# A second neighbour sum with 28 gathered tiles in plain batches, and one-hot rows with columns innermost

### What does this kernel compute?

```python
# second layer: deg = 2 * 200000 / 12500 = 32
nbrs = nbr[order].reshape(N, deg)
def _layer(h, nbrs, Wr, Wi, br, bi, tr, ti, ebr, ebi):
    h = _crelu(h @ W.T + b)
    w = _evolution_row(deg, tr, ti)
    out = w[0] * h
    for k in range(deg):
        out = out + w[1 + k] * h[nbrs[:, k]]
    return out + (ebr + 1j * ebi).astype(jnp.complex64)
h = _layer(h, nbrs, W1r, ...)      # the first sum
h = _layer(h, nbrs, W2r, ...)      # the second sum
# fourth layer
deg_out = jax.ops.segment_sum(ones_e, src, num_segments=n)
norm_src = jax.lax.rsqrt(jnp.maximum(deg_out, 1.0))
```

### What was edited?

The second sum has 28 gathered tiles and 70 dense ones, of which 12 build their counts. Its gathers add nothing on the way: eight plain gathers fill a batch of eight rows for each node, three batches have room, and VectorE reduces each batch to one row and adds the four batch sums of a tile. The place of each batch's reduction in the loop comes from the table of ends.

In the degree count and in the low digits of the counts, the one-hot rows lie with the column (or group) innermost, so that both inputs and the output step by one element; two wider copies of the row of numbers (`iota_wide`, `iota_quad`) serve as the second input. TensorE reads the one-hot rows with a step of 8 (or 4) elements. ScalarE builds the low digits of one group in four in place of three in five.

The step data are loaded back in three parts in place of two, since the batches lie in their room; attention waits for the counts that fit.

```diff
-SECOND = 21
+SECOND = 28
-ACCS, LANES, SECOND_LANES = 4, 4, 3
+ACCS, LANES = 4, 4
+BATCH, BATCH_SLOTS = 8, 3
+BATCHES = DEG // BATCH
...
-    for j in range(SECOND):
-        time = (j + 2) * total // (SECOND + 2)
+    for i in range(SECOND * BATCHES):
+        time = (i + 2) * total // (SECOND * BATCHES + 3)
         early = min(time // SECOND_SLOT, ROUND)
-        ends.append((early + (time - early * SECOND_SLOT) // FIRST_SLOT, DENSE2 + j))
-    return spread(ends)
+        at = early + (time - early * SECOND_SLOT) // FIRST_SLOT
+        batches[at] = i
+        if i % BATCHES == BATCHES - 1:
+            ends.append((at + 1, DENSE2 + i // BATCHES))
+    return *spread(ends), batches
...
     def far(i):
 
-        return i % 5 in (0, 2, 4)
+        return i % 4 == 0
...
                 e.tensor_tensor(to[:, s, :, :],
-                                of[:, cols].rearrange("p (c o) -> p c o", o=1).to_broadcast(
-                                    [LOAD_PARTS, HIST_COLS, width]),
-                                iota_half[0:LOAD_PARTS, 0:width].rearrange("p (o w) -> p o w", o=1).to_broadcast(
-                                    [LOAD_PARTS, HIST_COLS, width]), ALU.is_equal).then_inc(made)
+                                of[:, cols].rearrange("p (o c) -> p o c", o=1).to_broadcast(
+                                    [LOAD_PARTS, width, HIST_COLS]),
+                                iota_wide[0:LOAD_PARTS, 0:width, :], ALU.is_equal).then_inc(made)
...
-                m = e.matmul(hist, low_store[:, s, c, :], high_store[:, s, c, :], start=(i == c == 0),
+                m = e.matmul(hist, low_store[:, s, :, c], high_store[:, s, :, c], start=(i == c == 0),
...
                 low_hot[c % 2],
-                low_code[t % 2][:, g:g + HOT_GROUPS].rearrange("p (c o) -> p c o", o=1).to_broadcast([P, HOT_GROUPS, P]),
-                iota_half[:, :].rearrange("p (o w) -> p o w", o=1).to_broadcast([P, HOT_GROUPS, P]),
+                low_code[t % 2][:, g:g + HOT_GROUPS].rearrange("p (o c) -> p o c", o=1).to_broadcast([P, P, HOT_GROUPS]),
+                iota_quad[:, :, :],
                 ALU.is_equal).then_inc(lows_made)
...
-        for lane, j, r, _ in lane_rounds(SECOND, SECOND_LANES):
-            if r:
-                e.wait_ge(*lane_landed("second", SECOND_LANES, j, r - 1))
-            elif j >= SECOND_LANES:
-                e.wait_ge(dense_added, ADDS * (PLACE2[DENSE2 + j - SECOND_LANES] + 1))
-            for a in range(ACCS):
-                at = (r * ACCS + a) * GATHERED + BUILT + j
-                e.indirect_dma_start(next_lanes[:, lane, a * D:(a + 1) * D], None, next_rows,
-                                     bass.IndirectOffsetOnAxis(gather_idx[:, at:at + 1], 0), bounds_check=None,
-                                     compute_op=ALU.add if r else ALU.bypass).then_inc(
-                    lane_landed("second", SECOND_LANES, j, r)[0], 16)
+        e.wait_ge(steps_back, 16)
+        for i in range(SECOND * BATCHES):
+            j, g = divmod(i, BATCHES)
+            if i >= BATCH_SLOTS:
+                e.wait_ge(batch_summed, i - BATCH_SLOTS + 1)
+            for r in range(BATCH):
+                at = (g * BATCH + r) * GATHERED + GATHERED - SECOND + j
+                e.indirect_dma_start(batch_rows[:, i % BATCH_SLOTS, r, :], None, next_rows,
+                                     bass.IndirectOffsetOnAxis(gather_idx[:, at:at + 1], 0),
+                                     bounds_check=None).then_inc(rings.landed("second", i)[0], 16)
+
+    def batch_vector(e, i):
+
+        j, g = divmod(i, BATCHES)
+        to = batch_sum if g else tile_sums[j % 2]
+        if g > 1:
+            e.wait_ge(batch_added, (BATCHES - 1) * j + g - 1)
+        if g == 0 and j >= 2:
+            e.wait_ge(dense_added, ADDED[PLACE2[DENSE2 + j - 2] + 1])
+        e.wait_ge(*rings.landed("second", i))
+        e.tensor_reduce(to, batch_rows[:, i % BATCH_SLOTS, :, :].rearrange("p r c -> p c r"), AX.X,
+                        ALU.add).then_inc(batch_summed)
+        if g:
+            e.wait_ge(batch_summed, i + 1)
+            e.tensor_tensor(tile_sums[j % 2], tile_sums[j % 2], batch_sum, ALU.add).then_inc(batch_added)
 
     def window2_vector(e):
         for now in range(SECOND_END):
...
+            if now in BATCH_AT:
+                batch_vector(e, BATCH_AT[now])
```

More of the change, by code:

```diff
@@ L220, in end2_table @@
 def end2_table():
-    ends = [(GROUPS * (t + 1) + 1, t) for t in range(DENSE2)]
+    ends, batches = [(GROUPS * (t + 1) + 1, t) for t in range(DENSE2)], {}
     total = SECOND_SLOT * ROUND + FIRST_SLOT * BUILT * GROUPS
-    for j in range(SECOND):
-        time = (j + 2) * total // (SECOND + 2)
+    for i in range(SECOND * BATCHES):
+        time = (i + 2) * total // (SECOND * BATCHES + 3)
         early = min(time // SECOND_SLOT, ROUND)
-        ends.append((early + (time - early * SECOND_SLOT) // FIRST_SLOT, DENSE2 + j))
-    return spread(ends)
+        at = early + (time - early * SECOND_SLOT) // FIRST_SLOT
[3 more added lines that the diff above has]
+    return *spread(ends), batches
 ORDER, BEGINS = end_table()
@@ L234 @@
 FIRST_END = BEGINS[-1] + END_HOPS
-ORDER2, BEGINS2 = end2_table()
+ORDER2, BEGINS2, BATCH_AT = end2_table()
 STARTS2 = {at: q for q, at in enumerate(BEGINS2)}
@@ L269, in program @@
     iota_half = sb("iota_half", [P, P], BF16)
+    iota_quad = sb("iota_quad", [P, P, HOT_GROUPS], BF16)
     wide_few = sb("wide_few", [P, FEW_SLOTS, 2 * D])
@@ L352, in program @@
     low_hot = [onehot[:, 4 + 2 * i:6 + 2 * i, :].rearrange("p s e -> p (s e)").bitcast(BF16).rearrange(
-        "p (g e) -> p g e", e=P) for i in range(2)]
+        "p (e g) -> p e g", g=HOT_GROUPS) for i in range(2)]
     high_hot = [[a_[:, i * HOT_GROUPS * GROUP_COLS // 2:(i + 1) * HOT_GROUPS * GROUP_COLS // 2].bitcast(
@@ L384, in program @@
     rings = Rings(gathered, (("mean", GATHER_SLOTS, [1] * STEPS), ("first", LANES, [ACCS] * GATHERED * LAPS),
-                             ("second", SECOND_LANES, [ACCS] * SECOND * LAPS),
+                             ("second", BATCH_SLOTS, [BATCH] * SECOND * BATCHES),
                              ("attention", ATTENTION_SLOTS // DRAWN,
@@ L443, in program @@
     dense_added = sem("dense_tile_added")
+    batch_summed = sem("gathered_batch_summed")
+    batch_added = sem("gathered_batch_added")
     rel_steps = Tally(sem("relation_score_steps"))
@@ L527, in program @@
     high_store, low_store = (keys[0][0:LOAD_PARTS, at:at + HIST_SLOTS * HIST_COLS * w // 2].bitcast(BF16).rearrange(
-        "p (s c w) -> p s c w", s=HIST_SLOTS, c=HIST_COLS) for at, w in ((0, NODE_TILES), (2 * LANE // 4, P)))
+        "p (s w c) -> p s w c", s=HIST_SLOTS, c=HIST_COLS) for at, w in ((0, NODE_TILES), (2 * LANE // 4, P)))
     hist = pass_bank[0][:, 0:NODE_TILES]
+    iota_wide = acc[:, 60 * P:60 * P + P * HIST_COLS // 2].bitcast(BF16).rearrange("p (w c) -> p w c", c=HIST_COLS)
     edge_rows_sb = [acc[:, i * 3 * P:(i + 1) * 3 * P].bitcast(I32) for i in range(2)]
@@ L586, in hist_scalar @@
                     at = i * HIST_COLS + c
-                    e.activation(to[:, c, :], iota_half[0:LOAD_PARTS, :], ACT.Abs, bias=low_digit[:, at:at + 1],
+                    e.activation(to[:, :, c], iota_half[0:LOAD_PARTS, :], ACT.Abs, bias=low_digit[:, at:at + 1],
                                  scale=-1.0).then_inc(hist_far)
@@ L674, in prep_vector_program @@
         own().tensor_copy(ident_half[:, :], ident[:, :]).then_inc(n.sem, n.up())
+        own().tensor_copy(iota_wide[:, :, :], iota_half[:, :].rearrange("p (w o) -> p w o", o=1).to_broadcast(
+            [P, P, HIST_COLS])).then_inc(n.sem, n.up())
+        own().tensor_copy(iota_quad[:, :, :], iota_half[:, :].rearrange("p (w o) -> p w o", o=1).to_broadcast(
+            [P, P, HOT_GROUPS])).then_inc(n.sem, n.up())
         own().tensor_copy(j_row, s_int).then_inc(n.sem, n.up())
@@ L1353, in count_tensor @@
         e.wait_ge(highs_made, b + 1)
-        e.matmul(count_bank[b % 4][:, 0:GROUP_COLS], low_hot[c % 2][:, i, :], high_hot[b >= ROUND][c % 2][:, i, :],
+        e.matmul(count_bank[b % 4][:, 0:GROUP_COLS], low_hot[c % 2][:, :, i], high_hot[b >= ROUND][c % 2][:, i, :],
                  start=True, stop=True).then_inc(built)
@@ L1661, in end_part @@
         return end_bank[0][:, (t % 2) * 2 * P:(t % 2) * 2 * P + columns]
-    ADDS = 3
+    ADDS = [3 if t < DENSE2 else 1 for t in ORDER2]
+    ADDED = list(itertools.accumulate(ADDS, initial=0))
     DENSE_ALL = 2 * DENSE + DENSE2
-    next_lanes = step_data[:, 2 * STEP_COLS:2 * STEP_COLS + SECOND_LANES * ACCS * D].rearrange(
-        "p (l c) -> p l c", c=ACCS * D)
+    batch_rows = step_data[:, STEP_COLS:STEP_COLS + BATCH_SLOTS * BATCH * D].rearrange(
+        "p (s r c) -> p s r c", s=BATCH_SLOTS, r=BATCH)
+    batch_sum, tile_sums = gather_ring[:, GATHER_WORDS - 3 * D:GATHER_WORDS - 2 * D], [
+        gather_ring[:, GATHER_WORDS - (2 - i) * D:GATHER_WORDS - (1 - i) * D] for i in range(2)]
     def second_gpsimd(e):
```

(27 more changed lines are left out.)

### Where does the old version spend its time?

How to read it: one execution, slowest core, us unless ns; L and a number is a source line. 1 busy time by engine, 2 the same in 40 slices (tenths; PEclk the granted TensorE clock), 3 DMA queues, 4 the chain that set the end, 5 groups by cost and what they waited for, 6 DMA issues and landing times.

```text
span 10582.5 us, 182727 instructions
## 1 busy us (share of the span) xinstructions
PE 8145.7 (77%) x41951; PEld 6369.2 (60%) x41951; DVE 7527.7 (71%) x24609; ACT 6254.2 (59%) x18928; POOL 7348.7 (69%) x7060
## 2 busy tenths in 40 slices
PE   3344555555788889898889999988888888848987
PEld 2233444444466667676777877766666666636665
DVE  5678655665866767565663444778888888889999
ACT  6977777777866666311110001768888888856665
POOL 0066777777178888888838888846666666639995
PEclk9999655555899999999999999975555555557776
DMA  2021222222588888999977777322222222210000
GB/s 49 1 73 47 52 53 53 53 53 53 175 219 202 215 216 207 253 264 244 249 238 227 231 229 196 48 60 50 50 49 50 49 49 50 49 40 1 1 1 25
DMA packets 655988, 1170.53 MB, mean 111 GB/s; under 512 B 140942, under 2 KB 565074, under 8 KB 632158
## 3 DMA queue, kind: packets, MB, share of 16 engines
q0 software_dynamic: 363536, 437.35, 22.0%
q10 hardware_dynamic: 25344, 574.83, 14.2%
q1 hardware_dynamic: 266062, 146.67, 5.4%
HBM read 885.82 MB, written 278.99 MB: 110 GB/s over the span
## 4 chain that ended last, share of the span: by engine, by line
POOL 33%; PE 21%; DVE 17%; issue 13%; ACT 11%; DVEq 3%; DMA 2%; SPq 1%; ACTq 0%; POOLq 0%
POOL step_data L1407 12%; POOL onehot L2110 9%; PE bank L1368 7%; POOL step_data L1679 7%; POOL gather_ring L1407 4%; PE bank_tile L1965 3%; DVE keys L1054 2%; ACT keys L587 2%; ACT onehot L983 2%; PE bank L994 2%; DVE keys L1063 2%; ACT onehot L981 2%; PE bank_tile L1975 2%; DVE arena L1027 2%; DVE keys L1945 1%
## 5 line engine op out<-in xcount | busy, mean ns | idle before, releaser
L969 POOL DMA_INDIRECT gather_ring<-mean_rows,step_data x1660 | 1593.8, 960 | 950.6 <-DVE arena L766 396.9
L994 PE MATMUL bank<-gather_ring,onehot 128*128 128x130 f32 x3320 | 1041.8, 460 | 1057.5 <-DVE arena L1027 725.4
L1368 PE MATMUL bank<-arena 128*128 128x384 bf16 x9506 | 1799.2, 329 | 26.4 <-DMA arena<-split_out 24.4
L1368 PE MATMUL bank<-arena,keys 128*128 128x384 bf16 x9408 | 1791.4, 330 | 9.3 <-DMA arena<-split_im 9.3
L1407 POOL DMA_INDIRECT step_data<-hidden,window_idx x960 | 1548.7, 1613 | 318.1 <-issue 291.5
L994 PEld LDWEIGHTS bank<-gather_ring,onehot 128*128 128x128 f32 x3320 | 806.4, 307 | 1282.1 <-issue 884.0
L1368 PEld LDWEIGHTS bank<-arena 128*128 128x128 bf16 x9506 | 1308.1, 138 | 329.9 <-issue 43.4
L1368 PEld LDWEIGHTS bank<-arena,keys 128*128 128x128 bf16 x9408 | 1294.1, 138 | 318.0 <-issue 34.3
L1679 POOL DMA_INDIRECT step_data<-next_rows,window_idx x672 | 1120.0, 1667 | 343.8 <-issue 314.2
L1889 POOL DMA_INDIRECT gather_ring<-attention_rows,step_data x834 | 787.0, 944 | 498.2 <-PE bank_tile L1965 232.7
L1889 POOL DMA_INDIRECT keys<-attention_rows,step_data x826 | 779.1, 943 | 385.4 <-PE bank_tile L1965 236.7
(11 more groups left out here) (348 smaller groups left out, 20189.0 us busy)
## 6 DMA issues: line engine op xcount, KB each, us to landing
keys<-count_rows ACTq DMA_DIRECT2D x56, 3136.0 KB
arena<-count_rows ACTq DMA_DIRECT2D x56, 3136.0 KB
count_rows<-arena ACTq DMA_DIRECT2D x29, 3136.0 KB
count_rows<-keys ACTq DMA_DIRECT2D x29, 3136.0 KB
gather_ring<-mean_rows,step_data POOLq DMA_INDIRECT x1660, 2.5
step_data<-hidden,window_idx POOLq DMA_INDIRECT x960
gather_ring<-attention_rows,step_data POOLq DMA_INDIRECT x834
keys<-attention_rows,step_data POOLq DMA_INDIRECT x826
```

Of the source, the lines that this page charges most:

```text
L969: e.indirect_dma_start(ring_at(rings.slot(name, i), SUM_COLS, SUMS - 1), None, rows, bass.IndirectOffsetOnAxis(src_idx[:, i:i + 1], 0), bo ...
L994: e.matmul(pass_bank[i % N_SUM_BANKS][:, 0:SUMS], onehot[:, i % STEP_SLOTS, :], ring_at(rings.slot(name, i), SUM_COLS, SUMS), start=True, ...
L1368: m = e.matmul(pass_bank[n % 2][:, 0:SPLIT_COLS], counts[t % 2][:, :, h], split[:, h, :], start=(h == 0), stop=(h == NODE_TILES - 1))
```

### How long did it take before?

| what | value |
|---|---|
| time, median of 3 runs | 10578.17 us (10574.7 to 10587.33) |
| the profiled execution's own time | 10584.2 us |
| its span | 10582.5 us |
| busy PE / DVE / ACT / POOL | 77% / 71% / 59% / 69% |
| degree count | about 60 to 515 us |
| first sum | about 2900 to 5515 us |
| second sum, first to last gather | 5536.9 to 6887.5 us |
| dense matmuls of both sums (L1368) | 18914 |
| gathers of the first / second sum | 1280 / 672 |

### Did it help?

Faster: a run takes 1.7% less time than it did.

The changed kernel takes 10402.49 us (median of 8 runs, 10395.17 to 10410.11), the kernel before in the same comparison 10580.01 us (10573.01 to 10587.33): a ratio of 0.9833, 95% interval 0.9822 to 0.9844, so about 178 us less. The forecast was 10270 us, 310 us less.

The account below looks back on a forecast made before the run. The degree count was taken as paced by ScalarE, the second sum as held by GpSimd's gathers and TensorE together. Sum: 10578 - 140 (degree count) - 170 (second sum), about 10270 us, range 10170 to 10420.

Parts of the forecast that it names:

- 170 us there: Second sum (5537 to 6990 us), held by GpSimd's gathers and TensorE together: both engines allow a stretch about 170 us shorter.
- 140 us for the degree count: Degree count (about 60 to 515 us): likelier case, faster VectorE rows, pace shared at about 310 us, 140 us saved.
- Both engines allow a shorter stretch: Second sum: TensorE loses 150 us of matmuls, 896 plain gathers need 963 to 1305 us, so about 170 us shorter.
- gathers that stay dear: Second sum, way to the other side: 896 plain gathers need 1950 us, kernel about 11000 us; slower by over 0.2%: 0.08.
- A plain gather takes 945 ns, with some 0.5 us of idle beside: Second sum, GpSimd: 896 plain gathers need 963 us at the least, 1305 with today's idle, most expected to stay.
- TensorE's 80 us of idle: Second sum: seven tiles fewer take away 150 us of matmuls and at most the 80 us idle beside.
- The sums of eight rows: Second sum: VectorE's 112 batch sums, about 1.2 us each by element rate, fit into its idle time.
- Two bf16 operands with unit steps run near twice as fast on VectorE: Degree count: VectorE's 200 high and 150 low groups take about 190 us, against 365 us at today's mean of 1042 ns.
- ScalarE builds 50 groups, 212 us: Degree count after the change: ScalarE builds 50 groups in 212 us, where it built 118 of 200 before.
- 50 at the worst: Degree count, less likely case: VectorE stays at today's mean of 1042 ns and paces at about 400 us; 50 us saved.
- The first sum gains nothing: First sum: it keeps its gathers, so faster low digits there gain nothing.

### Why was the prediction right in direction and too large?

The main cause of the gain is the second sum: seven tiles moved from TensorE to gathers that had become cheap enough to carry them. TensorE's busy time from the first gather of that sum to attention's fell from 1380 to 1235 us, and the stretch from 1460 to 1312 us, 148 of some 180 us saved (131 to 148 us over the executions of this second sum). The prediction had 170 us there, with the same reason. It had 140 us for the degree count, which gave 25. The measured 10402 us lie in the stated range, 10170 to 10420 us, by 18 us only, and 17 us came from the first sum, which was put at nothing: that the range held owes something to luck.

- "Both engines allow a shorter stretch" held, and needs both halves of the change. With plain gathers and the old 21 tiles the stretch was 1407.5 us, with TensorE busy 97% of it; with 28 tiles and the old adding gathers it was 1808.8 us, with TensorE idle for 524 us and the kernel at 10942.15 us, near the 11000 us that the prediction gave for gathers that stay dear. Together they gave 1312 us.
- "A plain gather takes 945 ns, with some 0.5 us of idle beside", 1305 us for 896, came near for the wrong sizes: from first to last they ran 1268 us, 1.42 us each, against 2.01 us of an old one. One took 1.10 us on average and the idle between two was 0.32 us. The 0.51 us of idle read from the kernel before were too many, since 344 us were divided among the gathers of which 111 us lie ahead of the first; the two misses cancel. That some of TensorE's 80 us of idle would go too did not come true: 77 us are left. VectorE waits 141.6 us in order for rows to land, and TensorE 53.9 us for VectorE's end of a tile.
- The sums of eight rows were put at 1.2 us by their elements; they take 1.96 us. VectorE is busy 834 of 1312 us there and GpSimd waited only 16.6 us for a slot that a sum has to free, so this cost little.
- "Two bf16 operands with unit steps run near twice as fast on VectorE" held: 971 to 566 ns and 1218 to 685 ns for the two sizes, 1.7 to 1.8 times. This agrees with the Trainium skill's page "VectorE: DVE Perf Modes", section "What auto-detection actually checks", by which two-source operations reach a doubled rate where every tensor is 16-bit with a step of one.
- The step that failed is "ScalarE builds 50 groups, 212 us", at the 385 ns an activation that it took before, and with it TensorE's matmuls at their old pace: the price of a step in the rows was put at nothing, with no reason given. (The sum was too high by its own rows: 118 groups in 422 us are 3.6 us each, since activations overlap, so 179 us for 50.) ScalarE took 301 us for 49 groups. The degree count was to give 140 us or 50 at the worst, and gave 25. The new order of the rows serves VectorE, but two other engines touch the same bytes, and both now step by eight bf16 elements, 16 bytes. ScalarE's eight activations that write with this step take 4.99 us in place of 2.43 us, and TensorE's matmuls that read with it 5.96 us for 32 in place of 2.77 us, which is what 32 take in a kernel that reads without a step at the same granted clock, 0.50. Both lie in one loop: ScalarE's rows, TensorE's sum of them, and the slot that ScalarE may then fill again, 7.97 us for four groups.

With ScalarE's rows alone written (and read) side by side, the kernel took 10324.24 us (ratio 0.9751 to the kernel before, where the change had 0.9833); with TensorE's reads alone made contiguous 10365.87 us (0.9789); with both 10265.30 us (0.9696), and the mean sum, which follows the degree count, then began at 368.0 us in place of 513.2. In the last two TensorE reads VectorE's rows in another order than they are written in, so the counts are not the degrees: these two show what a step costs and are not kernels to use. So the two stepped accesses cost 145 us in this stage, more than the 115 us that it missed: without them it gives 170 us. The share of groups that ScalarE builds changed together with the order of the rows, and no run takes these two apart.

The Trainium skill's page "SBUF — State Buffer", in the box on cachelines under "Door 1: The DMA port swizzle", says that consecutive accesses within one 16-byte line run at full speed and that each access to a new line costs extra. The traces agree for two of three accesses: a step of 16 bytes doubles the time of ScalarE's writes here (2.43 to 4.99 us for eight) and that of TensorE's matmuls through its moving rows. TensorE's weight loads show little of it: one took 140 ns as recorded before and 147 ns with that step, and in both neighbour sums, where the low digits now have a step of 8 bytes, 98 and then 112 to 113 ns. So the price of a step belongs to the access, and has to be read for each.

- "The first sum gains nothing" was wrong by about 20 us. It took 2637.6 us before, and 2644.0 us with the second sum's change and the old rows; with the new low digits it took 2620.2 us. That the rows of low digits made it is shown by their being the only part of the change in that stage, and by all runs: it took 2612 to 2625 us in five kernels with the new low digits and 2638 to 2645 us in three with the old; how they do it (VectorE is busy 117 us less there, GpSimd's gathers 21 us less) was only seen and not tested.

### What carries over to other kernels?

A layout chosen for one engine's fast rate has to be priced at every engine that touches the tile: look for the step, in bytes, of each writer and each reader, and above all for those in the same ring of slots, whose times add. Where work is to be moved from one engine to another, first ask whether the receiver's cost for one unit allows it; a cheaper unit and a larger share can each be worth little, or do harm, without the other.

### What did the runs show of the hardware that was not expected?

- A ScalarE activation of 125 x 128 bf16 takes 305 ns, as an eighth of eight in a row, where it writes its elements side by side (2.44 us for eight) and 624 ns where it writes every eighth (4.99 us).
- Matmuls of 98 bf16 columns follow each other every 76 to 82 ns with contiguous operands, every 181 ns where weights and moving rows are both read with a step of 16 bytes, and every 175 ns where only the moving rows are (by their starts in the traces). All runs with stepped rows had a granted clock of 0.50 in that stage, so their pace at 1.00 is not shown.
- The granted clock of these matmuls does not tell their pace without a step: the 1600 of the degree count were busy 149.5 us in the kernel before, at 1.00 (2.4 GHz), and 149.5 us in the kernel with the second sum alone, whose degree count is the same, at 0.50 (1.2 GHz). It fell to 0.50 at about 70 us in six of the eight profiled executions and stayed at 1.00 to about 1150 us in two. In the kernel with the second sum alone it stood as follows (windows; TensorE was busy 7.51 of the 20 us in which it fell), with the stage as long as before; the line behind is that of its matmuls.

```profile
60.00:80.00 20.00, 7.51 (x20) 3.08 (x21) 8.88 (x20) 0.00 (x0) 3.00 (x3) 0.74 0.79 148
80.00:500.00 420.00, 158.20 (x1603) 134.32 (x1602) 285.38 (x341) 403.18 (x1047) 9.98 (x10) 0.50 0.03 8
```

```profile
L612 PE MATMUL bank<-keys 125*128 125x98 bf16 x1600 | 149.5, 280 | 224.4 <-ACT keys L600 223.3 <-DVE keys L577 1.1
```

- The second sum's old gathers, 128 rows of 512 bytes each and seven in eight of them adding, hold GpSimd for 1.62 to 1.67 us on average, and an adding one for 1.54 us at the least; the plain ones of the change take 1.10 us on average, half of them 0.94 us or less.
